# Longer filler runs, a third set of key and query slots, and new instruction orders in a two-stage feed-forward and attention kernel

## The chip, the cores and the metric

The kernel runs on the 8 cores of one Trainium2 chip. Each core works on 2 of the 16 sequences and reads all weights; the cores do not talk to each other. The metric is the device time in microseconds of the slowest core.

## The reference

Three blocks follow each other on x of 16 x 512 x 256 in fp32:

```
x = x + 0.5 * ffn(layernorm(x))
x = x + attn(layernorm(x))
x = x + 0.5 * ffn(layernorm(x))
...
def fp4_quant_dequant(x):          # blocks of 16 along the last dimension
    scale = max(max(abs(xb)) / 6, 1e-12)
    idx = searchsorted(_MID, abs(xb / scale))
    return _GRID[idx] * sign(xb) * scale
...
gate, y = fp4_linear(x, w_gate), fp4_linear(x, w_up)      # 256 -> 704
ffn = fp4_linear(silu(gate) * y, w_down)                  # 704 -> 256
...
attn: 16 heads of 16, q = k = v = x, causal, softmax, no projections
```

fp4_linear quantizes both its operands in blocks of 16 to the values 0, 0.5, 1, 1.5, 2, 3, 4, 6 times a scale.

## The kernel before

Each core has 1024 rows of x, 8 tiles of 128. The feed-forward stage runs twice over them, so its tiles are numbered 0 to 15, and pairs of tiles 0 to 7; attention stands between tile 7 and tile 8. The whole of x, all weights and all intermediates stay in SBUF.

The work of each engine is a list written out by hand: TENSOR_ORDER, VECTOR_ORDER, SCALAR_ORDER and GPSIMD_ORDER name each step as stage:number, and the engine issues the steps in exactly that order, each after waiting on semaphores for what it needs. PSUM_ORDER says for each of 8 banks which steps use it one after the other. So an order that puts a step early makes everything behind it on that engine wait for it.

The stages are these. Weights (ten parts, w_...): VectorE finds the block maxima (w_top, w_den, w_rs), GpSimd scales (w_norm), ScalarE takes magnitudes (w_mags), VectorE rounds to the grid (w_grid_y, w_grid_code), GpSimd scales back (w_quant), TensorE transposes (w_turn), and each fp32 value is split into a high part (w_hi) and the remainder (w_sub, w_lo). Rows of x go the same way by pairs of tiles: ln_stats, ln_var, ln_pow, rstd, center, x_top, x_den, x_rc, x_norm, x_mags, x_grid_y, x_grid_code, x_quant, turn_x, x_hi, x_lo. Each tile then has three chunks of columns: gate_up (six products, on TensorE), gate (silu, on ScalarE) and h_mul (VectorE); the tile's 704 hidden columns are quantized by h_top, h_den, h_rs, h_norm, h_mags, h_grid_y, h_grid_code and h_quant, turned by turn_h, h_hi, h_sub and h_lo, multiplied by down, and added by add_y. gate_up:3 to gate_up:5 belong to tile 1, gate_up:12 to tile 4, which is the first of pair 2.

Attention runs over 8 groups G of 4 heads: groups 0 to 3 are the first sequence of the core, 4 to 7 the second. attn_stats, attn_var, attn_pow, attn_rstd, ln_apply and values normalize a sequence; turn_q, q_hi and q_lo put q, transposed and split in two parts, into qT, which holds one sequence. copy_slots(G) copies the heads of a group from qT into slots by six DMAs on SyncE's queue, so that high and low parts lie under each other; score multiplies them, exps is the exponential, mask sets zeros, pv multiplies by the values and a column of ones, o_copy, turn_o, rsum and context bring the result back to rows, and add puts it on x. A group has 8 scores and 8 exps and 4 pv. The slots have two sides in turn, so copy_slots(G) waits until the scores of group G-2 are done, and q_hi:2, which overwrites qT, waits for all copies of groups 0 to 3.

warm:n is a run of WARM[n] filler products of 128 x 128 by 128 x 512 in bf16, on a constant tile, whose result nobody reads.

Of the kernel before, what the change touches and what calls it, by code (L numbers as in the profile page):

```python
# [17 lines left out]
F32 = mybir.dt.float32  # L18
# [26 lines left out]
    pv:11 turn_o:1 score:27 score:28 pv:12 score:29 score:30 score:31 pv:13 turn_o:2 pv:14 pv:15 score:32  # L45
    score:33 score:34 turn_o:3 score:35 score:36 warm:5 score:37 pv:16 score:38 score:39 score:40 pv:17
    score:41 pv:18 score:42 pv:19 score:43 score:44 turn_o:4 score:45 score:46 score:47 pv:20 score:48
    score:49 pv:21 score:50 score:51 pv:22 score:52 pv:23 pv:24 score:53 score:54 turn_o:5 pv:25 score:55
    score:56 score:57 score:58 pv:26 score:59 pv:27 score:60 score:61 pv:28 score:62 score:63 pv:29 turn_o:6
    pv:30 turn_x:4 pv:31 turn_x:5 turn_o:7 gate_up:24 gate_up:25 gate_up:26 gate_up:27 gate_up:28 gate_up:29  # L50
    gate_up:30 gate_up:31 gate_up:32 gate_up:33 gate_up:34 turn_h:8 turn_x:6 gate_up:35 h_sub:8 gate_up:36
    gate_up:37 gate_up:38 down:8 turn_h:9 turn_h:10 gate_up:39 h_sub:9 gate_up:40 h_sub:10 down:9 down:10
    turn_x:7 gate_up:41 turn_h:11 gate_up:42 gate_up:43 gate_up:44 gate_up:45 gate_up:46 gate_up:47
    turn_h:12 h_sub:11 turn_h:13 h_sub:12 down:11 down:12 h_sub:13 turn_h:14 turn_h:15 down:13 h_sub:14
# [3 lines left out]
    ln_stats:0 ln_var:0 w_top:0 x_top:0 rstd:0 w_top:1 w_den:0 w_den:1 x_den:0 w_rs:0 x_rc:0 ln_stats:1
    w_top:2 w_rs:1 w_den:2 w_grid_y:0 w_top:3 w_grid_code:0 w_den:3 w_top:4 x_top:1 w_den:4 w_grid_y:1
    ln_var:1 w_grid_code:1 x_grid_y:0 w_rs:2 x_grid_code:0 w_rs:3 w_rs:4 w_top:5 w_top:6 w_den:5 rstd:1  # L60
    w_rs:5 x_den:1 w_grid_y:2 w_top:7 w_grid_code:2 w_grid_y:3 x_lo:0 w_grid_code:3 w_den:6 w_den:7 x_rc:1
    w_rs:6 w_rs:7 w_grid_y:4 w_grid_y:5 w_grid_code:4 w_grid_code:5 w_grid_y:6 h_mul:0 w_grid_code:6
    w_grid_y:7 x_grid_y:1 w_grid_code:7 x_grid_code:1 ln_stats:2 h_mul:1 w_grid_y:8 ln_var:2 w_grid_y:9
    x_top:2 w_grid_code:8 w_grid_code:9 h_mul:2 x_lo:1 h_top:0 x_top:3 h_den:0 h_mul:3 h_rs:0 h_mul:4 rstd:2
    h_mul:5 x_den:2 h_top:1 h_grid_y:0 x_rc:2 h_grid_code:0 x_den:3 h_grid_y:1 x_rc:3 h_grid_code:1 h_mul:6
    x_grid_y:2 h_mul:7 x_grid_code:2 x_grid_y:3 h_mul:8 x_grid_code:3 h_den:1 h_top:2 h_rs:1 h_den:2 h_rs:2
    h_mul:9 x_lo:2 h_mul:10 h_grid_y:2 h_mul:11 h_grid_code:2 add_y:0 h_top:3 h_grid_y:3 h_mul:12
    h_grid_code:3 h_grid_y:4 h_grid_y:5 h_mul:13 h_grid_code:4 h_den:3 h_mul:14 h_rs:3 h_top:4 h_grid_code:5
    h_mul:15 h_grid_y:6 h_grid_y:7 h_grid_code:6 h_grid_code:7 h_mul:16 x_lo:3 h_mul:17 h_den:4 h_top:5
    h_rs:4 h_den:5 h_rs:5 add_y:1 h_grid_y:8 h_mul:18 h_grid_code:8 h_grid_y:9 h_grid_y:10 h_grid_code:9  # L70
    h_grid_y:11 h_grid_code:10 h_grid_code:11 add_y:2 add_y:3 attn_stats:0 h_mul:19 attn_var:0 h_mul:20
# [1040 lines left out]
```

## Time and profile before

| What | Value |
|---|---|
| Median of 2 runs | 220.89 us (218.1 to 223.67) |
| The profiled execution's own time | 219.33 us |
| Its span on the slowest core (core 0) | 217.6 us |
| Spans of all cores | 214.2 to 217.6 us |
| TensorE busy in matmuls | 190.8 us (88%) |
| VectorE busy | 151.4 us (70%) |
| ScalarE busy | 139.5 us (64%) |
| GpSimd busy | 113.5 us (52%) |
| DMA queue of SyncE | 10.56 MB |

A busy share is a mean over the whole span, and the kernel has stages with different limits, so the table alone does not say what bounds it. Matmul records overlap each other, as they are pipelined: the distance from one start to the next is what one costs when the engine is full. The time of a run is that of the slowest core and has a small part outside the span.

### The profile page before, as it was taken

Reading aid. Unit: us, or ns where it says so; the run is one execution under the profiler, and the core shown is the slowest. Engines: PE = TensorE matmul, PEld = TensorE weight load, DVE = VectorE, ACT = ScalarE, POOL = GpSimd, SP = SyncE. Lnnn points to the kernel's source line nnn. Section 1 sums busy time; section 2 is a strip of 40 time slices with the busy share of each in tenths; the row PEclk is TensorE's granted clock in tenths of the full one; section 3 lists DMA queues with packets and bytes.
Section 4 is the critical chain, followed back from the end, with each engine's and each line's share of the span. In section 5 each row is a group of like instructions: output and inputs, shape, how many; then the busy total and the mean of one; then the engine's idle time right before and its main releaser. Section 6 shows DMA issues by size and latency. Waiting matters only on the chain.

```text
span 217.6 us, 3931 instructions; the slowest of 8 cores (214.2 to 217.6 us)
## 1 busy us (share of the span) xinstructions
PE 190.8 (88%) x1232; PEld 138.6 (64%) x1232; DVE 151.4 (70%) x408; ACT 139.5 (64%) x269; POOL 113.5 (52%) x120
## 2 busy tenths in 40 slices
...
GB/s 123 220 241 8 0 0 2 3 0 0 3 2 2 0 3 71 163 57 147 46 102 92 158 44 137 108 47 2 0 3 0 2 0 24 51 0 0 53 24 48
DMA packets 6335, 10.79 MB, mean 50 GB/s; under 512 B 1068, under 2 KB 4524, under 8 KB 6316
## 3 DMA queue, kind: packets, MB, share of 16 engines
q1 hardware_dynamic: 6316, 10.56, 25.0%
...
## 4 chain that ended last, share of the span: by engine, by line
PE 38%; issue 14%; POOL 13%; DVE 12%; DMA 11%; SPq 5%; ACT 5%; POOLq 1%; ACTq 0%; DVEq 0%
PE psum L860 6%; DMA slots<-qT 6%; PE psum L846 5%; DMA area<-in_L_ffn_w_up 4%; SPq L526 4%; POOL h_q L595 4%; PE psum L790 4%; PE psum L791 4%; PE psum L792 4%; POOL h_n L589 3%; PE psum L823 3%; PE psum L824 2%; POOL x_q L583 2%; PE psum L826 2%; POOL area L560 2%
## 5 line engine op out<-in xcount | busy, mean ns | idle before, releaser
L710 ACT ACTIVATE area<-psum 128x1024 f32<-128x1024 f32 (+3 forms) x64 | 40.8, 708 | 12.2 <-PE psum L846 11.8
L790 PE MATMUL psum<-gu_hi,xT_hi 128*128 128x480 f32 (+1 forms) x96 | 38.1, 397 | 0.3 <-issue 0.2
L791 PE MATMUL psum<-gu_lo,xT_hi 128*128 128x480 f32 (+1 forms) x96 | 36.5, 381 | 0.0
L792 PE MATMUL psum<-gu_hi,xT_lo 128*128 128x480 f32 (+1 forms) x96 | 36.5, 380 | 0.0
L675 ACT ACTIVATE silu<-psum,gate_scale 128x240 f32<-128x240 f32 (+1 forms) x48 | 21.8, 454 | 22.4 <-PE psum L792 22.2
L595 POOL TENSOR_TENSOR h_q<-h_code,h_den 128x704 f32<-128x704 bf16 x16 | 22.1, 1389 | 24.0 <-DVE h_code L1006 24.0
L602 POOL TENSOR_SCALAR_AFFINE_SELECT area<-area 128x512 f32<-128x512 f32 x32 | 20.2, 638 | 24.8 <-ACT area L710 24.7
L589 POOL TENSOR_TENSOR h_n<-h,h_rs 128x704 f32<-128x704 f32 x16 | 22.1, 1391 | 15.7 <-DVE h_rs L993 15.7
L823 PE MATMUL psum<-dn_hi,hT_hi 128*128 128x256 f32 x96 | 27.4, 288 | 0.5 <-ACT hT_hi L694 0.5
L846 PEld LDWEIGHTS psum<-slots 48*128 48x128 f32 x128 | 12.0, 202 | 23.9 <-issue 17.7
L824 PE MATMUL psum<-dn_lo,hT_hi 128*128 128x256 f32 x96 | 26.8, 281 | 0.0
L860 PE MATMUL psum<-area,vext 128*32 128x512 f32 (+3 forms) x256 | 26.3, 492 | 0.4 <-DVE ctxo L1069 0.3
L846 PE MATMUL psum<-slots 48*128 48x512 f32 (+3 forms) x128 | 22.5, 414 | 4.2 <-DMA slots<-qT 3.7
L975 DVE SCALAR_TENSOR_TENSOR h<-psum,gate_scale,silu 128x240 f32<-128x240 f32 (+1 forms) x48 | 21.2, 451 | 3.8 <-ACT silu L675 2.1
L826 PE MATMUL psum<-dn_hi,hT_lo 128*128 128x256 f32 x80 | 22.5, 281 | 0.0
L790 PEld LDWEIGHTS psum<-gu_hi,xT_hi 128*128 128x128 f32 x96 | 18.3, 191 | 3.2 <-issue 0.6
L792 PEld LDWEIGHTS psum<-gu_hi,xT_lo 128*128 128x128 f32 x96 | 18.3, 191 | 2.6
L791 PEld LDWEIGHTS psum<-gu_lo,xT_hi 128*128 128x128 f32 x96 | 18.4, 191 | 2.1
L998 DVE SCALAR_TENSOR_TENSOR h_y<-psum,h_n 128x352 f32<-128x352 f32 x32 | 15.8, 518 | 5.1 <-ACT psum L682 5.0
L687 ACT ACTIVATE hT_hi<-psum 128x768 fp32r<-128x768 f32 x16 | 12.8, 813 | 10.2 <-PE psum L802 8.0
L823 PEld LDWEIGHTS psum<-dn_hi,hT_hi 128*128 128x128 f32 x96 | 18.1, 188 | 1.8 <-ACT hT_hi L694 1.1
L824 PEld LDWEIGHTS psum<-dn_lo,hT_hi 128*128 128x128 f32 x96 | 18.1, 188 | 0.0
...
## 6 DMA issues: line engine op xcount, KB each, us to landing
...
```

The costliest lines, as they stand in the source:

```text
L589: pool.tensor_tensor(blocks(h_n[:, i % 2, :]), blocks(h[:, i % 2, :]), per_block(h_rs[:, i % 2, :], HB), ALU.mult).then_inc(q["h_norm"], 1)
L595: pool.tensor_tensor(blocks(h_q[:, i % 2, :]), blocks(h_code[:, i % 2, :]), per_block(h_den[:, i % 2, :], HB), ALU.mult).then_inc(q["h_qua ...
L675: act.activation(silu[:, n % NC, 0:cols], bank("gate_up", n)[:, 0:cols], ACT.Silu, scale=gate_factor(i)).then_inc(q["silu"], 1)
L710: act.activation(prob[kt][:, 2 * hp:2 * hp + 2, :], two_banks("score", n)[:, :, 0:S - kt * P], ACT.Exp, scale=float(HD) ** -0.5).then_inc( ...
L790: pe.matmul(both, hi[:, k, :], gu_hi[:, k, w], start=(k == 0), stop=False)
L791: pe.matmul(both, hi[:, k, :], gu_lo[:, k, w], start=False, stop=False)
L792: mm = pe.matmul(both, lo[:, k, :], gu_hi[:, k, w], start=False, stop=(k == KD - 1))
L823: pe.matmul(y, hi[:, k, :], dn_hi[:, k, :], start=(k == 0), stop=False)
L824: mm = pe.matmul(y, hi[:, k, :], dn_lo[:, k, :], start=False, stop=(k == NI - 1))
L826: pe.matmul(y, lo[:, k, :], dn_hi[:, k, :], start=False, stop=False)
L846: mm = pe.matmul(two_banks("score", n)[:, hh, 0:S - kt * P], keyT[rows, G % 2, hp, kt * P:(kt + 1) * P], queryT[rows, G % 2, hp, kt * P:S] ...
L860: mm = pe.matmul(attn_o(G)[32 * j:32 * j + 32, kt * P:S], vext[:, G // NG, kt, head_of(G % NG, j), :], prob[kt][:, j, :], start=(kt == 0), ...
```

## The change

- WARM has eleven entries instead of six, and warm:0 has 63 products instead of 17. warm:1 to warm:6 stand between the steps of the first weights and the first tile, warm:7 behind the h_sub:1 of the first stage, warm:8 ahead of turn_h:6 near the end of the first stage, warm:9 at the end of attention and warm:10 ahead of down:14. The former warm:5 (2 products) between the scores of group 4 is gone.
- slots has three sides (SIDES). copy_slots(G) waits for the scores of group G-3, there is a semaphore for each side, and score waits on that of its side.
- All four orders and the order of the banks are written anew. The steps and their number are otherwise the same.

The lines of code:

```
-    17, 2, 2, 3, 6, 2
+    63, 2, 2, 3, 2, 2, 1, 4, 3, 1, 1
...
+    SIDES = 3
...
-        slots = sb("slots", [P, 2, 2, 2, S], F32R)
+        slots = sb("slots", [P, 2, SIDES, 2, S], F32R)
...
-        copied = [sem(f"copied{side}") for side in range(2)]
+        copied = [sem(f"copied{side}") for side in range(SIDES)]
...
-                if G > 1:
-                    sp.wait_ge(at["scores"], 2 * TPS * (G - 1))
+                if G >= SIDES:
+                    sp.wait_ge(at["scores"], 2 * TPS * (G - SIDES + 1))
...
-                    for side in range(2):
-                        act.wait_ge(copied[side], 16 * COPIES * 2)
+                    for side in range(SIDES):
+                        act.wait_ge(copied[side], 16 * COPIES * len(range(side, NG, SIDES)))
...
-                pe.wait_ge(copied[G % 2], 16 * COPIES * (G // 2 + 1))
+                pe.wait_ge(copied[G % SIDES], 16 * COPIES * (G // SIDES + 1))
```

Of the orders, the beginning and the stretch into attention on TensorE:

```
-    warm:0 w_turn:0 warm:1 w_sub:0 warm:2 w_turn:1 turn_x:0 w_sub:1 warm:3 w_turn:2 gate_up:0 w_turn:3
-    w_sub:2 w_sub:3 w_turn:4 w_turn:5 w_sub:4 gate_up:1 w_sub:5 w_turn:6 w_turn:7 gate_up:2 turn_x:1 w_sub:6
-    gate_up:3 gate_up:4 gate_up:5 w_turn:8 gate_up:6 w_sub:7 w_sub:8 w_turn:9 gate_up:7 gate_up:8 gate_up:9
-    w_sub:9 turn_h:0 gate_up:10 h_sub:0 turn_x:2 gate_up:11 down:0 gate_up:12 gate_up:13 gate_up:14
...
-    turn_q:1 gate_up:23 h_sub:5 down:4 down:5 turn_h:6 h_sub:6 warm:4 score:0 score:1 score:2 down:6 score:3
-    score:4 pv:0 score:5 score:6 score:7 pv:1 turn_h:7 score:8 pv:2 h_sub:7 pv:3 score:9 score:10 turn_o:0
-    down:7 score:11 score:12 score:13 pv:4 score:14 score:15 score:16 score:17 score:18 pv:5 score:19 pv:6
-    pv:7 score:20 score:21 turn_q:2 score:22 turn_q:3 score:23 pv:8 score:24 pv:9 score:25 pv:10 score:26
...
+    warm:0 w_turn:0 warm:1 w_turn:1 w_sub:0 warm:2 w_sub:1 warm:3 turn_x:0 warm:4 w_turn:2 warm:5 w_turn:3
+    gate_up:0 w_sub:2 w_sub:3 w_turn:4 w_sub:4 warm:6 w_turn:5 gate_up:1 w_sub:5 gate_up:2 gate_up:3
+    gate_up:4 turn_x:1 w_turn:6 w_turn:7 gate_up:5 gate_up:6 gate_up:7 gate_up:8 gate_up:9 gate_up:10
+    w_sub:6 w_sub:7 w_turn:8 gate_up:11 w_turn:9 w_sub:8 turn_h:0 w_sub:9 turn_h:1 h_sub:0 h_sub:1 warm:7
+    down:0 turn_x:2 down:1 gate_up:12 gate_up:13 gate_up:14 turn_h:2 turn_h:3 turn_x:3 h_sub:2 gate_up:15
+    h_sub:3 down:2 down:3 gate_up:16 gate_up:17 gate_up:18 gate_up:19 gate_up:20 turn_h:4 gate_up:21 h_sub:4
+    gate_up:22 gate_up:23 turn_q:0 turn_q:1 down:4 turn_h:5 h_sub:5 warm:8 turn_h:6 down:5 h_sub:6 score:0
+    score:1 score:2 down:6 turn_h:7 score:3 pv:0 h_sub:7 score:4 score:5 pv:1 score:6 down:7 score:7 score:8
+    score:9 score:10 pv:2 pv:3 score:11 score:12 pv:4 score:13 score:14 score:15 pv:5 score:16 score:17
+    turn_o:0 turn_q:2 pv:6 turn_q:3 score:18 score:19 pv:7 pv:8 score:20 score:21 score:22 pv:9 score:23
```

On GpSimd and VectorE, the beginning:

```
-    ones:0 consts:0 ln_pow:0 w_norm:0 x_norm:0 w_norm:1 w_quant:0 ln_pow:1 w_quant:1 x_quant:0 w_norm:2
-    w_norm:3 w_norm:4 w_norm:5 w_quant:2 w_quant:3 w_norm:6 x_norm:1 w_quant:4 w_quant:5 w_norm:7 w_quant:6
-    x_quant:1 ln_pow:2 w_quant:7 h_norm:0 x_norm:2 x_norm:3 h_quant:0 x_quant:2 x_quant:3 h_norm:1 h_norm:2
+    ones:0 consts:0 ln_pow:0 w_norm:0 w_norm:1 ln_pow:1 w_norm:2 w_norm:3 w_norm:4 x_norm:0 w_quant:0
+    w_quant:1 w_norm:5 x_quant:0 w_quant:2 w_quant:3 w_quant:4 w_norm:6 w_quant:5 x_norm:1 w_quant:6
+    x_quant:1 w_norm:7 h_norm:0 h_norm:1 w_quant:7 ln_pow:2 h_quant:0 h_quant:1 x_norm:2 h_norm:2 x_quant:2
...
+    ln_stats:0 ln_var:0 w_top:0 x_top:0 rstd:0 w_top:1 w_den:0 w_den:1 w_rs:0 w_rs:1 ln_stats:1 w_top:2
+    ln_var:1 w_den:2 x_den:0 w_rs:2 w_top:3 w_grid_y:0 w_den:3 w_top:4 w_rs:3 w_top:5 w_den:4 w_den:5 w_rs:4
+    w_grid_y:1 x_rc:0 w_grid_code:0 w_grid_code:1 w_grid_y:2 w_rs:5 w_grid_y:3 x_grid_y:0 w_grid_y:4
+    x_grid_code:0 w_grid_code:2 w_top:6 w_grid_code:3 w_den:6 w_grid_code:4 x_lo:0 w_rs:6 x_top:1 rstd:1
...
+    w_grid_code:9 ln_var:2 h_mul:6 h_mul:7 h_mul:8 h_grid_y:0 h_grid_y:1 h_grid_code:0 h_mul:9 h_grid_code:1
+    h_grid_y:2 h_grid_y:3 h_grid_code:2 h_grid_code:3 rstd:2 h_mul:10 x_den:2 x_den:3 x_rc:2 h_top:2
+    h_mul:11 h_den:2 h_top:3 h_rs:2 x_grid_y:2 h_den:3 x_grid_code:2 h_rs:3 x_rc:3 h_grid_y:4 h_grid_y:5
+    add_y:0 h_grid_code:4 h_grid_code:5 x_lo:2 h_grid_y:6 h_grid_y:7 h_grid_code:6 add_y:1 x_grid_y:3
```

In ScalarE's order q_hi:2 and q_hi:3 stand behind exps:17 (before behind exps:23), and x_mags:4 and x_mags:5 behind exps:61 and exps:63 (before behind exps:46 and exps:61). In GpSimd's order x_quant:4 and x_quant:5 stand behind mask:31. values:0 stands ahead of ln_apply:0 on VectorE, before behind it. Further back, down:9 moves behind gate_up:41 (before gate_up:40) and down:10 behind gate_up:47 (before gate_up:40).

## Rows read from the trace of the kernel before

**Rows 1.** List of cores: span from first to last instruction, mean granted TensorE clock
```profile
core 0: 217.6 us, clock 0.937
...
core 3: 214.2 us, clock 0.952
```

**Rows 2.** Stretches of core 0: length, busy PE, PEld, DVE, ACT, POOL, clock, DMA
```profile
6.70:11.00 4.30, 0.00 (x0) 0.00 (x0) 4.13 (x17) 0.00 (x1) 1.09 (x2) 1.00 1.03 220
11.00:15.60 4.60, 0.00 (x0) 0.00 (x0) 4.10 (x11) 2.51 (x5) 3.10 (x3) 0.51 1.02 259
...
40.00:50.00 10.00, 10.00 (x56) 8.51 (x55) 9.81 (x30) 7.92 (x21) 7.05 (x7) 1.00 0.00 0
...
120.00:125.00 5.00, 3.20 (x33) 1.84 (x30) 1.38 (x3) 1.34 (x3) 1.66 (x3) 0.87 1.02 155
125.00:130.00 5.00, 5.00 (x21) 1.63 (x21) 2.72 (x13) 4.20 (x7) 3.20 (x5) 0.50 0.36 52
```

**Rows 3.** Timeline of core 0 up to 35 us: start, length, engine, operation, idle before
```profile
1.52 5.16 PE L875 MATMUL psum<-idle_work 128*128 128x512 bf16 x17 [1.52 <-DVE idle_work L1073]
...
4.06 2.13 PEld L875 LDWEIGHTS psum<-idle_work 128*128 128x128 bf16 x10 [0.28 <-issue]
...
9.90 1.06 POOL L560 TENSOR_TENSOR area<-area,w_rs 120x512 f32<-120x512 f32 x1 [4.04 <-DVE w_rs L900]
...
15.65 1.03 PE L735 MATMUL psum<-ident,area 120*128 120x120 f32 x4 [8.97 <-POOL area L565]
...
34.70 0.44 PE L790 MATMUL psum<-gu_hi,xT_hi 128*128 128x448 f32 x1 [0.17 <-issue]
```

**Rows 4.** Timeline of core 0 in the first feed-forward, VectorE and TensorE
```profile
51.84 0.68 DVE L968 TENSOR_TENSOR xT_lo<-psum,xT_hi 128x512 fp32r<-128x512 f32 x1
...
53.43 0.38 PE L790 MATMUL psum<-gu_hi,xT_hi 128*128 128x480 f32 x1
53.65 0.38 PE L791 MATMUL psum<-gu_lo,xT_hi 128*128 128x480 f32 x1
...
79.20 1.04 PE L835 MATMUL psum<-ident,xn 128*128 128x128 f32 x8
```

**Rows 5.** The chain of waits around the slot copies: start, length, what
```profile
83.32 0.73 SPq L526
...
86.70 4.58 DMA slots<-qT
...
109.31 4.13 DMA slots<-qT
...
115.49 0.58 SPq L526
...
123.31 1.24 PE psum L846 x5
```

**Rows 6.** Timeline of core 0 in attention, TensorE and ScalarE
```profile
104.58 1.06 PE L860 MATMUL psum<-area,vext 128*32 128x512 f32 x8
...
127.93 1.93 PE L860 MATMUL psum<-area,vext 128*32 128x512 f32 x8
...
155.13 0.48 PE L790 MATMUL psum<-gu_hi,xT_hi 128*128 128x480 f32 x1
...
113.54 1.09 ACT L702 ACTIVATE qT<-psum 128x512 fp32r<-128x512 f32 x2 [1.36 <-DMA slots<-qT]
...
123.85 3.84 ACT L710 ACTIVATE area<-psum 128x1024 f32<-128x1024 f32 x5 [3.66 <-PE psum L846]
```

**Rows 7.** Slot copies (line 526) issued from 83 to 92, then from 106 to 114
```profile
DMA to landing us min/median/max: 3.4/4.7/5.5
...
DMA to landing us min/median/max: 3.3/3.9/4.1
```

**Rows 8.** Groups of instructions of the page: busy, mean ns of one, idle before
```profile
L710 ACT ACTIVATE area<-psum 128x1024 f32<-128x1024 f32 (+3 forms) x64 | 40.8, 708 | 12.2 <-PE psum L846 11.8
...
L998 DVE SCALAR_TENSOR_TENSOR h_y<-psum,h_n 128x352 f32<-128x352 f32 x32 | 15.8, 518 | 5.1 <-ACT psum L682 5.0
```

More of the change, by code:

```diff
@@ L45 @@
[L45 to L54, printed above, removed]
@@ L56 @@
+    turn_h:14 turn_h:15 down:13 h_sub:14 h_sub:15 warm:10 down:14 down:15
 """
 VECTOR_ORDER = """
[L58 to L71, printed above, removed]
@@ new lines @@
+    x_grid_code:0 w_grid_code:2 w_top:6 w_grid_code:3 w_den:6 w_grid_code:4 x_lo:0 w_rs:6 x_top:1 rstd:1
+    w_grid_y:5 x_den:1 w_grid_code:5 x_rc:1 w_grid_y:6 w_top:7 w_grid_code:6 w_den:7 ln_stats:2 w_grid_y:7
+    x_grid_y:1 w_grid_code:7 x_grid_code:1 x_top:2 x_top:3 w_rs:7 h_mul:0 h_mul:1 h_mul:2 h_mul:3 h_top:0
+    x_lo:1 h_mul:4 h_den:0 w_grid_y:8 h_mul:5 w_grid_code:8 h_top:1 h_rs:0 h_den:1 w_grid_y:9 h_rs:1
+    w_grid_code:9 ln_var:2 h_mul:6 h_mul:7 h_mul:8 h_grid_y:0 h_grid_y:1 h_grid_code:0 h_mul:9 h_grid_code:1
@@ new lines @@
+    attn_rstd:0 h_den:5 values:0 h_mul:18 h_mul:19 h_mul:20 h_rs:5 h_top:6 ln_apply:0 h_den:6 h_mul:21
+    h_rs:6 h_grid_y:10 h_grid_y:11 h_grid_code:10 h_grid_code:11 q_lo:0 q_lo:1 h_grid_y:12 h_grid_y:13
+    h_grid_code:12 h_grid_code:13 add_y:4 h_mul:22 h_mul:23 h_top:7 h_den:7 h_rs:7 add_y:5 h_grid_y:14
+    h_grid_y:15 h_grid_code:14 h_grid_code:15 add_y:6 add_y:7 attn_stats:1 attn_var:1 o_copy:0 attn_rstd:1
+    ln_apply:1 values:1 rsum:0 context:0 q_lo:2 q_lo:3 o_copy:1 rsum:1 o_copy:2 context:1 rsum:2 context:2
@@ L144 @@
-    """,
-    """
-    warm:2 w_mags:5 w_turn:4 gate_up:2 w_turn:8 x_mags:2 gate_up:10 gate_up:12 turn_h:1 turn_h:2 h_mags:9
-    turn_h:4 turn_q:1 h_mags:15 down:6 pv:0 turn_o:0 pv:4 score:24 pv:12 turn_o:3 warm:5 pv:16 turn_o:4
-    pv:20 score:55 score:58 score:61 turn_o:6 gate_up:26 h_mags:17 turn_h:8 h_mags:20 turn_h:10 turn_x:7
-    h_mags:26 turn_h:12 h_mags:30 turn_h:14
-    """,
-    """
-    w_turn:0 w_mags:3 w_mags:7 w_turn:6 gate_up:6 turn_h:0 h_mags:3 turn_h:1 down:1 down:2 gate_up:22 down:4
@@ L169 @@
[L169 to L175 removed]
+    warm:0 w_turn:1 warm:5 w_turn:4 gate_up:2 w_mags:8 gate_up:9 w_turn:8 x_mags:2 down:1 turn_h:2 h_mags:9
@@ new lines @@
+    gate_up:21 down:4 down:5 score:2 score:4 score:9 score:12 score:15 turn_q:2 pv:8 score:29 score:32
+    score:34 turn_o:3 score:45 score:48 score:50 pv:24 pv:28 gate_up:26 gate_up:32 gate_up:36 down:8
+    h_mags:22 down:9 gate_up:44 gate_up:47 h_mags:29 h_mags:30 turn_h:14
+    """,
+    """
+    x_mags:0 warm:3 w_turn:2 w_turn:5 gate_up:4 gate_up:7 gate_up:10 turn_h:1 h_mags:7 turn_h:2 h_mags:8
+    gate_up:19 gate_up:23 h_mags:14 score:2 score:4 down:7 score:9 score:12 score:15 turn_o:0 score:19
@@ new lines @@
+    turn_x:5 gate_up:30 gate_up:34 gate_up:37 turn_h:9 turn_h:10 h_mags:26 turn_h:12 down:12 turn_h:15
+    """,
+    """
+    w_mags:3 w_turn:3 x_mags:1 w_turn:6 w_turn:9 warm:7 turn_x:2 gate_up:14 down:2 gate_up:20 h_mags:11
+    h_mags:13 turn_h:6 score:1 score:3 score:5 score:7 score:10 score:13 score:16 turn_q:3 score:22 score:25
+    score:27 score:30 score:35 score:37 score:39 score:41 score:43 score:46 score:49 score:52 score:55
+    score:58 score:61 score:63 turn_o:7 gate_up:29 h_mags:17 turn_h:8 x_mags:7 gate_up:40 h_mags:24
@@ new lines @@
+    """
+    w_mags:1 warm:1 warm:2 w_mags:5 warm:6 gate_up:1 gate_up:5 gate_up:8 h_mags:2 turn_h:0 h_mags:5
+    gate_up:13 turn_h:3 gate_up:17 turn_h:4 turn_q:1 turn_h:5 score:0 turn_h:7 score:6 score:8 score:11
+    score:14 score:17 score:18 score:20 score:23 score:26 score:28 score:31 score:33 score:36 score:38
+    score:40 score:42 score:44 score:47 turn_o:4 score:51 score:53 score:56 score:59 score:62 warm:9
+    gate_up:24 x_mags:6 turn_x:6 h_mags:18 gate_up:39 gate_up:41 gate_up:43 turn_h:11 turn_h:13 down:14
```

151 lines of the change are left out of this document (73 added, 78 removed).

## The prediction

> **What bounds the kernel now.** I read the list of cores first [rows 1]: the slowest core spans 217.6 us, core 3 214.2 us, and the slowest also has the lower granted clock, so some of the time is clock. Next the busy time by stretches, engine by engine [rows 2]. The reader should see three regimes. Until about 35 us TensorE waits for the chain of weights and first tile, which runs through VectorE and GpSimd. From 40 us on TensorE is busy 10.00 of 10 at full clock, with VectorE close behind (9.81): the feed-forward stages are bound by TensorE. In between lies attention, and there is a hole: from 120 to 125 us TensorE is busy 3.20 of 5 and ScalarE 1.34 of 5, and after it, from 125 to 130, TensorE is busy 5.00 of 5 at a granted clock of 0.50, the lower of its two levels, 1.2 GHz.
>
> The chain of waits says what the hole is [rows 5]. The last slot copy of group 3 goes out at 109.31 and lands 4.13 us later; only then may ScalarE write the next sequence's q at 113.54 [rows 6], because q_hi:2 waits for all copies that read the old one. q_lo:2 and q_lo:3 follow, SyncE issues the copy for group 4 from 115.49, it has landed 7.8 us later, and score:32 starts at 123.31. ScalarE sat 3.66 us idle before exps:32 [rows 6].
>
> Times below are those of the profiled execution: 219.33 us, 1.7 over its span of 217.6; the median of the runs shown, 220.89, is 1.6 above it. The marks are: first slot copy issued 83.32, first score 8.0 us later at 91.33 (86.70 + 4.58 of landing; I call it S), score:32 at S+32.0, first product of the second feed-forward at 155.13 = S+63.8 [rows 4 to 6].
>
> **The change, part by part.**
>
> *The fillers at the start.* 17 products become 63. The 17 took 5.16 us, the last ten of them 2.13, so 0.213 each, and the first seven 0.43, since the clock rose in between [rows 3]. 63 take 7 x 0.43 + 56 x 0.213 = 14.9 us and end at 16.4. All of TensorE's list stands behind them, so: when does real work come? The new GpSimd order puts w_quant:0 behind five w_norm and x_norm:0. VectorE gets the fourth weight part at 13.1 and must then do, at 0.6 us a large step, 0.3 a reciprocal and 0.1 to 0.2 a small one, w_top:3, w_grid_y:0, w_top:4, w_rs:3, w_top:5, w_rs:4, w_grid_y:1 and x_rc:0: 4.3 us, to 17.4. Then x_norm:0 and w_quant:0 at 1.06 us each [rows 3]: first transpose at about 19.7 instead of 15.65. So the fillers delay nothing and leave TensorE idle 3.3 us; before, the clock stood at 1.00 for 4.3 us of idleness and then at 0.51 [rows 2]. I take it that it mostly holds. If it falls, each TensorE hop of the chain costs half a microsecond more, 1 to 2 us in all.
>
> *The new orders of the first stage.* Going on in the same way through the new lists: the steps of the first tile and of the weight parts come in batches, gate_up:0 starts about as now, gate_up:1 at 30.0, gate_up:2 at 32.2 (before 34.70, [rows 3]). That is 2.5 us ahead, of which 1.7 is owed, since w_turn:6, w_turn:7, w_sub:6 and turn_x:1 stood ahead of gate_up:5 and now stand behind gate_up:4. Then the new order gives back more than the rest. VectorE is full until 50 us [rows 2], and its new list puts h_mul:10 and 11, h_top:3, h_den:3, h_rs:3, eight half-tile grid steps (0.52 each, 0.43 start to start, [rows 8]) and add_y:0 ahead of x_lo:2, less one pair of x grid steps: 0.8 + 0.8 + 0.4 + 8 x 0.43 + 0.4 - 1.2 = 4.6 us. x_lo:2, at 51.84 before, comes at about 56.8, and gate_up:12 at 57.9 instead of 53.43 [rows 4]. Against that TensorE has by then done turn_h:1, h_sub:1 and down:1 as well, 3.1 us. Net: 1.3 us behind. From there to turn_q:0 TensorE is full: twelve gate_up of six products 0.22 apart [rows 4], 1.30 each, three turn_h at 0.65, three h_sub at 0.34, turn_x 0.6, two down at 2.05 = 23.3 us, so turn_q:0 at 81.2 (before 79.20; 0.65 of this is that gate_up:23 now precedes it and turn_h:5 follows). The way from turn_q:0 to the first copy gets shorter: values:0 (four VectorE steps, 1.5 us) stood between ln_apply:0 and q_lo:0 and now stands ahead of ln_apply:0; 2.5 us instead of 4.1. First copy at 83.7 by this sum, which leaves out every semaphore hop; I take 84.3: **+1.0 us**, bounds -2 and +5 (all 4.6 us of the VectorE work come through).
>
> *The third slot set.* It costs no instruction: the copies stay 48, of 0.6 us issue each. In SyncE's queue the wait of copy_slots(2) goes, so its six issues follow group 1's at once; copy_slots(3) waits for the scores of group 0, not of group 1. In the new TensorE order score:7 stands behind down:7. From S: three scores 0.9, down:6 2.05, turn_h:7, score:3, pv:0, h_sub:7, scores 4 and 5, pv:1, score:6, down:7: 9.1 us. Group 3's copy goes out at S+9.2 and lands 7.4 us on: S+16.6 (before S+22.1, [rows 5]). Who waits behind it: q_hi:2 in ScalarE's order, now behind exps:17 (before exps:23), and all exponentials behind that. ScalarE reaches it at S+15.9: eighteen exponentials (64 take 40.8 us, [rows 8], 5.1 a group, 4.8 back to back), h_hi:7, h_lo:7, and 1.6 us for score:7. turn_q:2 needs ln_apply:1, which needs down:7 (S+9.0, before S+12.2): the add, 1.8 us of moments, 1.0 of GpSimd's power behind mask:4, three small steps, 1.6 of ln_apply: S+15.3. So q_hi:2 at S+16.8, q_lo:3 done S+18.8 (before S+24.1), group 4 landed 7.8 us on, **score:32 at S+27.2 instead of S+32.0: -4.8 us**. What is late next is TensorE: a group is 1.9 of scores, 2.75 of pv (1.06 the widest, [rows 6]) and 0.6 of turn_o, 5.2 us; four groups less the pv and turn_o left over, with 5.5 for down and turn_h and 1.3 for turn_q, make 25.5. So the gain can't pass 6.5; I keep -3 to -6.5.
>
> *One rule weighed.* With two groups' twelve copies in the queue a copy took 4.7 us to land at the median, with one group's six 3.9 [rows 7]. The Trainium skill (DMA: Bandwidth & Descriptors, Queues, rings and completion order) says that each DMA engine consumes the descriptors of a ring in ring order; by that, group 2's copies behind group 1's delay nothing ahead of them, and by the rows they could cost 0.8 us. The sum has neither, as group 1 followed group 0 before too.
>
> *The second half of attention.* From score:32 to gate_up:24 there were 31.8 us, in which ScalarE needed 22.5 (four groups of 4.8, six centers, x_mags). The rest was TensorE at the lower clock: a widest pv took 1.93 us where it took 1.06 [rows 6]. With no long hole before score:32 the clock should stay up. TensorE then needs 4 x 5.2 + 3.0 left over = 23.8, I allow 1.2 us of stalls, and the end takes 3.8 us instead of 3.2, since x_quant:4, x_mags:5 and x_quant:5 now stand behind the last mask or exponential: **28.8, -3.0 us**, bounds -0.5 (the clock falls again) and -4.5.
>
> *Second feed-forward.* Same work; down:9 and down:10 move behind gate_up:41 and gate_up:47, so the last gate_up comes 2 us sooner and the tail has as much more to do. 0, bounds -2 and +2. The small fillers (1 to 4 products) stand where TensorE waits.
>
> **Sum:** +1.0 - 4.8 - 3.0 = -6.8 from 219.33: **212.5 us**. The cores with the higher clock gain less in the second half, but they start from up to 3.4 us less [rows 1], and end near the same time.
>
> **The rivals.**
> 1. *The start eats the gain.* VectorE's list is the new wait: x_lo:2 late by 5 to 6 us, TensorE idle between 48 and 57, stalls again before turn_q:0. For it: VectorE is full there [rows 2]. Against it: gate_up:2 comes earlier. Attention starts 5 us later and then gives 5 to 6: 218 to 220.
> 2. *The wait moves.* turn_q:2 stands ahead of score:18; if ln_apply:1 is late, TensorE blocks there instead of before score:32, and the clock falls there. For it: turn_q:2 has 0.3 us to spare in my sum. The gain is 2 to 3 in all: 216.5 to 217.
> 3. *Slower.* The batched first stage leaves TensorE idle over 4 us between turn_h:0 and gate_up:12, and the clock falls in a stage that TensorE bounds. Place: 48 to 60 us. Price: 5 us of waiting, 5 us for a following 10 us at half clock, 2 at the start; attention gives back 6 at most: 225. It decides once h_quant:0 ends later than some 51 us.
> 4. *The change doesn't do what it says:* the clock falls in spite of the fillers between 16.4 and 19.7. It costs 1 to 2 us and lies in the range.
>
> **How the numbers follow.** Forecast (208 to 216, rival 4 in it): 0.60. Rival 1: 0.14. Rival 2: 0.13. Rival 3: 0.10. Better than 208: 0.03. The range holds the forecast's bounds and the two middle rivals: 206.5 to 219.5. Two per cent of 219.33, about what a measurement here can tell from no change, is 4.4 us: faster is below 215, slower above 223.7. Faster 0.63, same 0.26, slower 0.11.
>
> **What would show it.** Right: first transpose near 19.7 and the 63 products over by 17; gate_up:12 near 58; score:32 at 27 after the first; clock at 1.00 from 120 to 155. Wrong: TensorE busy well under 5 of 5 between 60 and 80 (rival 1), idle ahead of turn_q:2 (rival 2), a clock of 0.50 between 48 and 65 (rival 3). It fails most likely by the first term, worked through four lists by hand.

## The result and the profile after

The kernel after takes 213.62 us at the median, 211.81 at the least in 11 runs, against 220.89 before (10 runs). Every ratio here leaves out executions in which one die was disturbed, so that this one is not 213.62 to 220.89: it is 0.9773 with a 95% interval of [0.9726, 0.9821]. The gain is 1.8 to 2.7%. The profiled execution took 213.62 us, 1.5 over its span. The forecast was 212.5 in 206.5 to 219.5.

The list of cores of the kernel after answers to [rows 1]:

```profile
core 0: 208.9 us, clock 1.000
...
core 5: 207.9 us, clock 1.000
core 6: 211.4 us, clock 0.992
core 7: 212.1 us, clock 0.984
```

Six cores span 207.7 to 209.5 us at full clock, two are 2 to 4 us longer at a lower one, and the longest sets the time. So there are two things to explain: what the six gained, and what the two lost.

The stretches of core 0 of the kernel after (length, busy PE, PEld, DVE, ACT, POOL, clock, DMA share and GB/s) answer to [rows 2]:

```profile
6.70:11.00 4.30, 4.30 (x22) 1.94 (x21) 3.89 (x17) 0.19 (x1) 1.50 (x2) 1.00 1.00 229
11.00:15.60 4.60, 4.60 (x23) 2.10 (x22) 4.60 (x16) 2.36 (x6) 3.44 (x5) 1.00 0.97 272
...
40.00:50.00 10.00, 9.63 (x52) 7.49 (x50) 9.61 (x32) 8.13 (x21) 8.86 (x7) 1.00 0.01 2
...
60.00:80.00 20.00, 20.00 (x125) 18.25 (x124) 16.75 (x48) 11.51 (x24) 6.83 (x7) 1.00 0.01 2
...
120.00:125.00 5.00, 4.68 (x48) 2.07 (x48) 1.32 (x3) 3.94 (x7) 2.64 (x4) 1.00 1.03 153
125.00:130.00 5.00, 4.82 (x50) 2.08 (x48) 1.13 (x3) 4.25 (x7) 2.47 (x4) 1.00 1.02 151
```

The hole at 120 us is gone, and with it the clock of 0.50 behind it. The timeline of core 7, the slowest, in the start and the first feed-forward answers to [rows 3, 4]:

```profile
1.52 15.61 PE L877 MATMUL psum<-idle_work 128*128 128x512 bf16 x63 [1.52 <-DVE idle_work L1075]
...
18.15 0.60 PE L737 MATMUL psum<-ident,area 120*128 120x120 f32 x4 [1.01 <-issue]
...
30.42 0.45 PE L792 MATMUL psum<-gu_hi,xT_hi 128*128 128x448 f32 x1 [0.68 <-issue]
...
54.84 0.68 DVE L970 TENSOR_TENSOR xT_lo<-psum,xT_hi 128x512 fp32r<-128x512 f32 x1
...
55.88 0.38 PE L792 MATMUL psum<-gu_hi,xT_hi 128*128 128x480 f32 x1
...
78.83 1.03 PE L837 MATMUL psum<-ident,xn 128*128 128x128 f32 x8
```

Core 0 in attention answers to [rows 6] (S is the start of score:0, 90.37 there): q_hi:2 at 108.22, score:32 at 118.04, that is S+27.7, a widest pv in 1.06 us where before it took 1.93, gate_up:24 at 147.33:

```profile
108.22 1.19 ACT L704 ACTIVATE qT<-psum 128x512 fp32r<-128x512 f32 x2
...
118.04 0.50 PE L848 MATMUL psum<-slots 48*128 48x512 f32 x2
...
122.25 1.06 PE L862 MATMUL psum<-area,vext 128*32 128x512 f32 x8 [0.32 <-POOL area L604]
...
147.33 0.49 PE L792 MATMUL psum<-gu_hi,xT_hi 128*128 128x480 f32 x1
```

The chain of waits of core 7 answers to [rows 5]:

```profile
81.83 0.74 SPq L528
...
85.19 5.87 DMA slots<-qT
91.11 1.54 PE psum L848 x6
...
107.26 3.91 DMA slots<-qT
```

The first copy's last piece lands 5.87 us after its issue, where it was 4.58 before. S comes 9.3 us after the issue of the first copy on cores 6 and 7, and 7.9 to 8.05 us after it on the other six and on all eight of before. The stretches of core 0, then of core 7, around it:

```profile
88.00:91.00 3.00, 1.49 (x13) 1.02 (x11) 2.15 (x5) 2.69 (x5) 0.47 (x2) 1.00 1.04 156
91.00:96.00 5.00, 5.00 (x41) 3.37 (x37) 0.42 (x1) 4.50 (x6) 2.05 (x3) 1.00 1.04 160
```

```profile
88.00:91.00 3.00, 0.29 (x2) 0.00 (x0) 2.13 (x5) 2.74 (x5) 0.79 (x1) 0.94 1.06 158
91.00:96.00 5.00, 4.89 (x22) 4.26 (x23) 0.00 (x0) 2.64 (x3) 1.23 (x2) 0.50 1.04 157
```

Core 7 waits 1.3 us longer (2.8 against 1.5), falls to the lower level (1.2 GHz) and does 22 products in the next 5 us where core 0 does 41.

Slowest core against slowest core (core 0 before, core 7 after), the 5.5 us (217.6 less 212.1) are: first copy 83.32 to 81.83, -1.5; copy to S 8.0 to 9.3, +1.3; S to score:32 32.0 to 30.3, -1.7 (27.7 on core 0); score:32 to gate_up:24 31.8 to 29.2, -2.6; from there to the end 62.5 to 61.5, -1.0.

### The profile page after: what moved, and what is told of

Same layout as the page of the kernel before. It is cut to its first block, busy times and chain, and to the rows that moved or that the text cites. A ratio compares the mean times of both kernels' runs of the same rounds, so it can differ in the third digit from the quotient of the medians.

```text
span 212.1 us, 4033 instructions; the slowest of 8 cores (207.7 to 212.1 us)
## 1 busy us (share of the span) xinstructions
PE 196.2 (92%) x1284; PEld 142.9 (67%) x1284; DVE 150.8 (71%) x408; ACT 139.0 (66%) x269; POOL 113.0 (53%) x120
## 4 chain that ended last, share of the span: by engine, by line
PE 52%; DVE 10%; ACT 10%; DMA 8%; POOL 8%; issue 5%; SPq 4%; ACTq 0%; DVEq 0%; POOLq 0%
PE psum L792 7%; PE psum L793 6%; PE psum L794 6%; PE psum L825 5%; PE psum L862 5%; PE psum L826 5%; DMA slots<-qT 5%; PE psum L848 4%; PE psum L828 4%; DMA area<-in_L_ffn_w_up 4%; ACT area L712 3%; PE psum L802 3%; SPq L528 3%; DVE h L977 2%; POOL area L567 2%
## 5 line engine op out<-in xcount | busy, mean ns | idle before, releaser
L792 PE MATMUL psum<-gu_hi,xT_hi 128*128 128x480 f32 (+1 forms) x96 | 37.4, 389 | 0.8 <-issue 0.7
L597 POOL TENSOR_TENSOR h_q<-h_code,h_den 128x704 f32<-128x704 bf16 x16 | 22.2, 1388 | 18.3 <-DVE h_code L1008 16.9
L825 PE MATMUL psum<-dn_hi,hT_hi 128*128 128x256 f32 x96 | 28.6, 299 | 0.3 <-ACT area L712 0.2
L826 PE MATMUL psum<-dn_lo,hT_hi 128*128 128x256 f32 x96 | 27.7, 290 | 0.0
L848 PE MATMUL psum<-slots 48*128 48x512 f32 (+3 forms) x128 | 21.1, 391 | 3.7 <-DMA slots<-qT 2.8
L862 PE MATMUL psum<-area,vext 128*32 128x512 f32 (+3 forms) x256 | 23.1, 442 | 1.4 <-POOL area L604 1.1
L1014 DVE SCALAR_TENSOR_TENSOR x<-psum,x 128x256 f32<-128x256 f32 x16 | 6.7, 417 | 24.6 <-PE psum L826 24.6
L877 PE MATMUL psum<-idle_work 128*128 128x512 bf16 x84 | 21.9, 406 | 1.5 <-DVE idle_work L1075 1.5
L828 PE MATMUL psum<-dn_hi,hT_lo 128*128 128x256 f32 x80 | 23.2, 290 | 0.0
L977 DVE SCALAR_TENSOR_TENSOR h<-psum,gate_scale,silu 128x240 f32<-128x240 f32 (+1 forms) x48 | 20.3, 450 | 2.9 <-ACT silu L677 2.1
L825 PEld LDWEIGHTS psum<-dn_hi,hT_hi 128*128 128x128 f32 x96 | 18.9, 197 | 2.0 <-issue 1.4
```

Source lines behind the costliest of these rows:

```text
L597: pool.tensor_tensor(blocks(h_q[:, i % 2, :]), blocks(h_code[:, i % 2, :]), per_block(h_den[:, i % 2, :], HB), ALU.mult).then_inc(q["h_qua ...
L792: pe.matmul(both, hi[:, k, :], gu_hi[:, k, w], start=(k == 0), stop=False)
L825: pe.matmul(y, hi[:, k, :], dn_hi[:, k, :], start=(k == 0), stop=False)
L826: mm = pe.matmul(y, hi[:, k, :], dn_lo[:, k, :], start=False, stop=(k == NI - 1))
L828: pe.matmul(y, lo[:, k, :], dn_hi[:, k, :], start=False, stop=False)
L848: mm = pe.matmul(two_banks("score", n)[:, hh, 0:S - kt * P], keyT[rows, G % SIDES, hp, kt * P:(kt + 1) * P], queryT[rows, G % SIDES, hp, k ...
```

## The experiments

Each ratio is to runs of the kernel before on the same chip: the first four kernels shared one chip (before: 219.92 us), the next four another (220.34), the last four a third (218.21). Ratios of one chip are compared first; a comparison across chips says less. "The mark" of a step is the time at which it starts in the trace.

**1. The new orders with two slot sets.**

```
-    SIDES = 3
+    SIDES = 2
```

> The changed kernel (all new orders and fillers) with two slot sides instead of three, so the copy of group 2 waits for the scores of group 0 and that of group 3 for those of group 1. Theory (the third set is what brings score:32 forward): group 3's copy goes out about 5 us later, ScalarE stops behind exps:17 until it lands, score:32 comes at S+32 or later instead of S+27.2, the clock falls behind the hole; 219 to 222 us, about as before or slower. Rival (the new orders bring it, the slots not): within 1.5 us of the changed kernel, 213 to 215.

Measured: 228.26 us, 1.0305 [1.0211, 1.0398], slower than the 219 to 222 expected. Score:32 comes 35.3 to 38.6 us after S; on core 1, where it is 35.3 (S at 89.85), the next score follows 3.2 us behind it. Its timeline at score:32, and a stretch from there on:

```profile
125.18 0.79 PE L848 MATMUL psum<-slots 48*128 48x512 f32 x2 [2.25 <-DMA slots<-qT]
```

```profile
125.00:130.00 5.00, 4.82 (x26) 2.04 (x30) 0.68 (x2) 1.79 (x2) 0.70 (x1) 0.50 0.69 139
```

The orders of attention are made for the third set; with two sets the kernel is 3% slower than the one before. The late first landing is there too, on 2 of 8 cores, so it does not come from the early copies of group 2.

**2. The third set with the orders of before.** The kernel before with all edits of SIDES and its own orders, fillers and banks:

```
+    SIDES = 3
...
-                if G > 1:
-                    sp.wait_ge(at["scores"], 2 * TPS * (G - 1))
+                if G >= SIDES:
+                    sp.wait_ge(at["scores"], 2 * TPS * (G - SIDES + 1))
```

> The kernel before with three slot sides and nothing else. Theory (slots and orders need each other): group 3's copy is issued after score:7, lands near S+13, but q_hi:2 stands behind exps:23 and turn_q:3, so it can come only 1 to 1.5 us sooner; the hole before score:32 shrinks from 3.7 us of ScalarE idleness to about 2.3; 217 to 219 us on the scale where before is 219.3. Rival (the slots alone bring the gain): 212 to 214.

Measured: 0.9729 [0.9639, 0.9819], from two executions alone. The mark moved as reckoned, S+30.3 to S+30.6 instead of S+31.8 to S+32.1, but the gain is several times that, and by time it is as large as that of the whole change (0.9773). In the profiled execution core 0 spans 217.7 us and the others 210.1 to 214.5, so I read core 4. Its timeline ahead of score:32, and then that of core 4 of the kernel before:

```profile
120.21 0.90 PE L847 MATMUL psum<-slots 48*128 48x512 f32 x6 [1.32 <-DMA slots<-qT]
```

```profile
122.75 1.54 PE L846 MATMUL psum<-slots 48*128 48x512 f32 x6 [1.76 <-DMA slots<-qT]
```

TensorE waits 1.32 instead of 1.76 us and keeps its clock: the same six products take 0.90 instead of 1.54 us. From S to gate_up:24 core 4 takes 58.1 us where it took 62.4; 1.3 of this is the earlier mark, 3.0 come behind it. What I had left out was the clock.

**3. The start of before.** Orders, fillers (17, 2, 2, 3, 6) and banks of before up to score:0, those of after from there on, three sets.

> Orders, fillers and banks of the kernel before up to the first score (17 fillers, old first stage), those of the changed kernel from the first score on, three sides. Theory (the start brings nothing, the gain is all from the first score on): within 1 us of the changed kernel, 212.5 to 214.5. Rival (the 63 fillers and the new first stage bring part of it): 216 us or more.

Measured: 211.94 us, 0.9657 [0.9579, 0.9736]. The 46 more fillers and the new first stage bring nothing here: turn_q:0 stands at 77.8 us in the mean of the eight cores, in the kernel after at 79.0, and the first copy goes out at 82.0 in both. First copy to S is 8.0 on all eight, so what this kernel has over the kernel after by the marks is that no core's first copy is late. Against run 2 it has the new orders from score:0 on: score:32 at S+27.5 to S+28.8, and from gate_up:24 to the end 61.5 us instead of 62.4. By time the two are not told apart.

**4. Seven fillers ahead of score:0,** while TensorE waits for the first copy:

```
+                if n == 0:
+                    wait_free(pe, "score", n)
+                    for _ in range(7):
+                        pe.matmul(two_banks("score", 0)[:, 0, :], idle_work[:, 0:P], idle_work[:, :], start=True, stop=True)
                 pe.wait_ge(copied[G % SIDES], 16 * COPIES * (G // SIDES + 1))
-                wait_free(pe, "score", n)
+                if n:
+                    wait_free(pe, "score", n)
```

> The changed kernel with 7 filler products more, directly ahead of score:0, where TensorE is idle 1.5 to 2.8 us. Theory (the slowest core is one whose first slot copy lands over a microsecond late, after which its clock falls): no core shows a clock of 0.984 in this stretch, the slowest core comes down by 1.5 to 3 us to 209 to 210.5, the time to 211 to 212. Rival (the late copy itself, not the clock, makes the slow cores): the slow cores stay 1.3 us above the others, time 213 or more.

Measured: 211.41 us, 0.9614 [0.9556, 0.9672]. Core 1, whose first wait of 1.33 us is among the longest, and the stretch behind it:

```profile
90.61 0.92 PE L853 MATMUL psum<-slots 48*128 48x512 f32 x6 [1.33 <-DMA slots<-qT]
```

```profile
91.00:96.00 5.00, 5.00 (x40) 3.49 (x37) 0.42 (x1) 4.16 (x5) 0.69 (x2) 1.00 1.04 153
```

The mean clock is 0.998 to 1.000 on all cores, and they span 208.5 to 209.7. But S is now late on all eight, 8.7 to 9.3 us behind the first copy. So of the two losses of a late core, 3.7 us on core 7 of the kernel after, the clock had been the larger; why the copy lands late was still open.

**5. Eight fillers ahead of score:32 in the kernel before,** two sets and its own orders (the edit of 4, with `n == 32` and 8 products).

> The kernel before, two slot sets and its own orders, with eight filler products put ahead of score:32, after its score bank is free and ahead of its wait for the third group's copy. It takes the clock apart from the earlier copy. If TensorE's idle stretch ahead of score:32 is what brings the lower clock of the second half (0.5 to 0.8 between 125 and 140 us in the kernel before), then score:32 stays at 31.8 to 32.0 us behind score:0, the clock stays at 1.00 there, and score:32 to gate_up:24 takes 27.5 to 29.5 us instead of 29.9 to 31.8: ratio 0.985 to 0.99, some 217 us. Rival A, the lower clock is off the path (ScalarE's exponentials bound the second half): 0.995 to 1.005 at full clock. Rival B, the fillers themselves delay score:32 or sit behind the bank's release: slower, 1.00 to 1.01.

Measured: 215.70 us, 0.983 [0.9758, 0.9901]; score:32 at S+31.9 to S+32.1 as before, and from there to gate_up:24 28.0 to 28.4 us on six cores, 30 on two. Core 4 of the kernel before, then of this one:

```profile
120.00:125.00 5.00, 3.24 (x27) 1.89 (x26) 1.37 (x3) 1.41 (x2) 1.14 (x2) 0.77 1.06 157
125.00:130.00 5.00, 4.67 (x23) 1.63 (x22) 2.98 (x13) 4.04 (x8) 3.46 (x5) 0.54 0.20 31
```

```profile
120.00:125.00 5.00, 4.31 (x27) 2.15 (x24) 1.37 (x3) 2.51 (x4) 1.45 (x3) 1.00 1.03 151
125.00:130.00 5.00, 5.00 (x48) 1.71 (x46) 3.84 (x18) 4.93 (x10) 3.45 (x5) 1.00 0.38 60
```

No step up to score:32 comes earlier against S, and on six cores 2 to 3 us are gained behind it: this isolates the clock as a term of its own.

**6. Seventeen fillers at the start of the kernel after.**

```
-    63, 2, 2, 3, 2, 2, 1, 4, 3, 1, 1
+    17, 2, 2, 3, 2, 2, 1, 4, 3, 1, 1
```

> The kernel after with 17 fillers at the start, as before, instead of 63; all else as it is. My theory, the start is bound by the weight preparation on VectorE, ScalarE and GpSimd: the first transpose moves from 18 us back to 14 to 15 us and nothing behind it moves, gate_up:1 and turn_q:0 within 0.5 us, ratio to the kernel before 0.975 to 0.98 as for the kernel after. Rival A, the long run of fillers holds the clock for the weights' transposes: without it the clock falls to 0.5 between 12 and 25 us and turn_q:0 comes 1 to 2 us later, ratio 0.982 to 0.987. Rival B, the fillers delay the first transpose on the path: turn_q:0 comes 0.5 to 1.5 us sooner, 0.970 to 0.974.

Measured: 214.81 us, 0.9784 [0.9686, 0.9883], which by time alone fits all three. The marks tell that my theory was wrong. The first transpose does not return to 14 to 15 us; it comes at 17.2 to 18.7, since the new orders, not the fillers, hold it. turn_q:0 comes at 80.5 in the mean (79.7 to 81.3), 1.5 us after that of the kernel after (79.0). Rival A holds:

```profile
1.52 6.01 PE L877 MATMUL psum<-idle_work 128*128 128x512 bf16 x17 [1.52 <-DVE idle_work L1075]
17.18 1.03 PE L737 MATMUL psum<-ident,area 120*128 120x120 f32 x4 [9.64 <-POOL area L567]
```

Four transposes take 1.03 us here where they took 0.60 with the 63. Besides, score:32 comes at S+28.5 to S+29.1 on seven of the eight cores; see "The late landing".

**7. The second feed-forward's orders of before,** from gate_up:24 on, in the kernel after.

> The kernel after with the orders, fillers and banks of the kernel before from gate_up:24 on; up to there unchanged. By the marks the second feed-forward takes 61.6 us after against 62.5 before on core 0. My theory now: its new order is worth 0.7 to 0.9 us, and this kernel is that much slower than the kernel after: gate_up:24 to the end 62.3 to 62.5 us, ratio to the kernel before 0.980 to 0.982. What I had predicted, no effect: 61.6 us and 0.977.

Measured: 213.97 us, 0.9753 [0.9632, 0.9875]: not told apart by time. From gate_up:24 to the end it is 62.14 to 62.25 us on the eight cores, against 61.50 to 61.60 in the kernel after. The new order is worth 0.65 us.

**8. Old start and seven fillers:** kernel 3 with the edit of 4.

> The combination: up to the first score the orders, fillers and banks of the kernel before, behind it those of the kernel after, three slot sets, and seven fillers ahead of score:0 while TensorE waits for the first copy. My theory, the old start loses nothing and the fillers keep the clock at 1.00 at the attention's start: 210.5 to 211.5 us, ratio 0.955 to 0.962, level with or 0.5 us under the kernel after with the seven fillers alone. Rival, the old start's clock of 0.96 to 0.97 comes from its own idle stretches at 15 to 50 us and the fillers ahead of score:0 add nothing to it: as the run with the old start alone, 0.965 or above.

Measured: 215.43 us, 0.983 [0.9728, 0.9932]. I expected 210.5 to 211.5; by its ratio, on another chip, it is slower than kernel 3. S comes 8.4 us after the copy on all eight cores, as the six products of warm:4 stand just ahead in the old start, the seven come on top of them and end after the landing. And core 2, the slowest, waited 1.04 us ahead of score:32 and had the lower clock from 120 to 130 us. The wait is for a late copy of group 4 ("The late landing"). Its score:32, and the stretch behind it:

```profile
120.48 0.79 PE L853 MATMUL psum<-slots 48*128 48x512 f32 x2 [1.04 <-DMA slots<-qT]
```

```profile
120.00:130.00 10.00, 9.52 (x54) 3.69 (x58) 1.37 (x3) 4.59 (x8) 2.64 (x4) 0.51 0.84 122
```

**The late landing.** The DMA view of the stretch from 86 to 88 us, core 7 and then core 0 of the kernel after, shows what differs (queue, kind: packets, MB, share of 16 engines):

```profile
q1 hardware_dynamic: 117, 0.32, 96.1%
q8 instruction: 1, 0.02, 4.7%
```

```profile
q1 hardware_dynamic: 133, 0.36, 97.4%
```

A packet of instructions, 0.18 MB in 11 over the span or 16 KB each, took 4.7% of 16 engines for 2 us, that is one DMA engine for 1.5 us. By the marks it goes with TensorE's instructions: on core 7 it comes every 11 to 26 us, and with 46 fillers fewer (run 6) it stands at 73.9 and 99.1 on core 4 where it stood at 66.7 and 90.4.

The same happens at the next long wait, that of score:32 for the copies of group 4. In runs 3, 6 and 8 twelve cores have such a packet 2.5 to 3.4 us after the first of these six copies was issued; on eleven of them the last lands 8.5 to 9.2 us after that issue, on the other cores of these runs 7.6 to 8.0. Core 2 of run 8 is one (8.8 us), and so are seven cores of run 6. Not every packet does it: in run 1 five packets came 5.8 to 6.7 us after that issue, and the copies landed after 7.4 to 7.6 us.

**9. Seven narrow products more at the start,** which take next to no time but move TensorE's instructions on:

```
                 wait_free(pe, "warm", n)
+                if n == 0:
+                    for _ in range(7):
+                        pe.matmul(bank("warm", n)[:, 0:64], idle_work[:, 0:P], idle_work[:, 0:64], start=True, stop=True)
```

> The kernel after with seven products of 64 columns more ahead of its first filler run; they take next to no time, but every TensorE instruction behind them moves on by seven products in the instruction stream. The DMA view shows one 16 KB packet of instructions (queue 8) every 14 to 24 us, and in 32 cores of four kernels with the new first stage the first copy landed 8.7 to 9.3 us after its issue just where such a packet falls between 86 and 88 us (12 cores), and 8.0 us after it where it falls later (20 cores). My theory: this packet delays the copy and hence score:0, and its place is set by the number of TensorE instructions ahead. Then it falls at 86 to 87 us on all 8 cores, as in the run with seven fillers ahead of score:0, the first score comes 8.7 us or more after the copy on 6 to 8 cores, the clock falls behind it on most, and the kernel takes 214 to 217 us, ratio 0.975 to 0.99. Rival, the late landing is some other disturbance of the DMA: 0 to 3 cores late and 0.977 as for the kernel after.

(The count in this text is wrong: in the four kernels it was 14 late cores and 18 others.) Measured: all eight cores have the packet at 86 to 88 us, and on all eight S comes 8.95 to 9.44 us after the copy. 213.24 us, 0.9793 [0.9753, 0.9834], a little under the 214 to 217 expected and level with run 12 on the same chip, because there the slowest core is a late one already. Core 4, with the longest wait:

```profile
90.75 1.54 PE L848 MATMUL psum<-slots 48*128 48x512 f32 x6 [2.98 <-DMA slots<-qT]
```

**10. Fifty fillers at the start and seven ahead of score:0,** six fewer in all than in the kernel after.

> The kernel after with seven fillers ahead of score:0 and 50 instead of 63 at the start, six products fewer in all. My theory of the instruction packet: it falls behind 90 us on most cores instead of 86 to 87, the first score comes 8.4 us or less after the copy's issue, instead of 8.7 to 9.3 with 63, and the end is 0.5 to 0.9 us earlier: 210 to 211 us, ratio 0.953 to 0.96. Rival A, the copy's landing is not tied to it: first score at 8.7 to 9.3, ratio 0.961. Rival B, with 50 the clock falls ahead of the first transpose, and turn_q:0 is 0.5 to 1 us later: 0.962 to 0.966.

Measured: the packet falls at 89 us or later on all eight cores, and S is 8.0 to 8.1 us after the copy on all eight; clock at 1.00 behind it. The time is 212.25 us, 0.9752 [0.9713, 0.9792], and not 210 to 211, because rival B holds too: with 50 TensorE is idle 2.4 to 4.0 us ahead of the first transpose, the clock falls around it on six of the eight cores, and turn_q:0 comes at 79.6 in the mean, against 78.7 in run 12. Core 0:

```profile
1.52 13.68 PE L882 MATMUL psum<-idle_work 128*128 128x512 bf16 x49 [1.52 <-DVE idle_work L1080]
18.16 1.03 PE L737 MATMUL psum<-ident,area 120*128 120x120 f32 x4 [2.95 <-POOL area L567]
```

**11. The old start with 47 fillers** (kernel 3 with 17 made 47).

> The run with the old start (orders before up to score:0, orders after from there, three slot sets) with 47 fillers at the start instead of 17. With 17 the clock is 0.5 to 0.9 between 10 and 35 us and turn_q:0 comes at 76.9 to 78.9 us; the new first stage with 17 has turn_q:0 at 79.7 to 81.3 and with 63 at 78.0 to 80.1, so that the fillers are worth 1.0 to 1.5 us there. If they are worth the same with the old orders, turn_q:0 comes at 76 to 77.5 us and the kernel takes 209.5 to 211 us, ratio 0.95 to 0.96: the old orders of the first stage are then the better ones. Rival, with the old orders the start is bound by the weights' preparation on VectorE, ScalarE and GpSimd and the clock doesn't matter: turn_q:0 as with 17, ratio 0.965.

Measured: 211.36 us (210.59 to 211.66), 0.9707 [0.9677, 0.9738]. turn_q:0 at 77.9 us in the mean, as with 17 (77.8): the rival holds, the fillers bring nothing with the old orders. No core has a packet of instructions between 86 and 88 us, and S is 7.9 to 8.2 us behind the copy on all. The first copy goes out at 82.0 in the mean, in run 12 at 81.7, so its lead over run 12 does not come from the start.

**12. The kernel after again,** unchanged, on the chip of 9 to 11.

> The kernel after, unchanged, beside the three others on the same chip. 0.974 to 0.98 of the kernel before; one to three cores with a late first copy (over 8.5 us) and a lower clock behind it, and these are the longest. If the seven fillers ahead of score:0 are worth what the earlier run showed, the variant with 50 and seven is 1.5 to 2.5% below this one.

Measured: 213.41 us (211.62 to 214.57), 0.9793 [0.9744, 0.9843]. Four cores late (9.0 to 9.6 us), just those four with the packet between 86 and 88 us. Cores 2 and 6, whose copy landed in time after a wait of 1.6 us, lost the clock too. Against expectation the gap to run 10 is 0.5%, not 1.5 to 2.5: what the fillers ahead of score:0 give, the missing ones at the start take in part (turn_q:0 0.9 us later). Run 11 is the best of these four, 1.0% under run 12, and so under the kernel before and the kernel after; run 4 had the lowest ratio, on another chip.

## Why the prediction was right, and where not

The mechanism held: an earlier copy of group 4, a shorter hole and the clock kept behind it. The time was 1.1 us off, and that it was so near is luck. On core 7, which sets the time, the five stretches changed by -1.5, +1.3, -1.7, -2.6 and -1.0 us, where +1.0, 0, -4.8, -3.0 and 0 were predicted. The errors, -2.5, +1.3, +3.1, +0.4 and -1.0, with -0.2 outside the span, nearly cancel; the third lies outside its own bounds of -3 to -6.5, since the clock fell there. Core 0, which kept its clock, would have given 210.4 us. By the prediction's own steps:

*The fillers at the start.* 63 end at 17.1 on core 7 (predicted 16.4), first transpose at 17.7 to 19.3 on the eight cores (19.7), clock kept. They delay it by little or nothing: with 17 (run 6) it comes at 17.9 in the mean, with 63 at 18.3. But TensorE was idle 0.05 to 1.9 us between the two and not 3.3, so the case that the step judged, a clock that holds over 3.3 us of idleness, did not arise. Run 10 had stretches of 2.4 to 4.0 us there, and the clock fell on six of eight cores.

*The orders of the first stage: +1.0 predicted, -0.4 measured.* The first copy comes at 82.0 in the mean of the cores, before at 82.4. The term was mis-sized by 1.4 us. Its steps: gate_up:2 at 30.4, not 32.2; x_lo:2 at 54.8, not 56.8, and gate_up:12 at 55.9, not 57.9; turn_q:0 at 78.8 on core 7, not 81.2. So the 2 us arise ahead of gate_up:2, where I had added VectorE steps in a row, and stay to the end of the stage. The kernel before and runs 6 and 11 show how it nets: the new orders alone cost more (turn_q:0 at 80.5 in the mean with 17 fillers, against 78.3 in the kernel before and 77.8 in run 3, whose start is the same), and 63 fillers give 1.5 of that back through the clock. A change with two parts that I had priced together was a loss of 2.2 and a gain of 1.5 in turn_q:0; the shorter way from turn_q:0 to the copy, 3.0 instead of 4.1 us (2.5 was predicted, and 0.6 put back for hops), repays 1.1.

*The third slot set: score:32 at S+27.2 predicted, at S+27.7 measured* on core 0, with q_hi:2 at S+17.9 instead of S+16.8: -4.3 instead of -4.8, inside its bounds (-1.7 on core 7, outside them). The prediction's sum has a slip here: q_lo:3 done at S+18.8 and 7.8 us more give S+26.6, not S+27.2. From q_hi:2 to score:32 it is 9.8 us in both kernels, so the slip hid half of the 1.1 us by which q_hi:2 was late. Runs 1 and 2 show that the mark needs both, the set and the orders: the set alone moves score:32 to S+30.4, the orders alone put it at S+35.3 or later. By time the set alone, with the old orders, is level with the whole change (0.9729, from two executions, to 0.9773), and the prediction gave it no price of its own. The cores say why: six cores of run 2 span 210.1 to 211.7 us and six of the kernel after 207.7 to 209.5, so the rest of the change is worth some 2 us on these, which its two late cores, at 211.4 and 212.1, take back.

*The rule weighed.* The slot copies issued from 81 to 86.5 us, row of core 0 of the kernel after, answer to [rows 7]:

```profile
DMA to landing us min/median/max: 3.4/4.1/4.7
```

First copy to S stays at 8.0 on all eight cores of runs 2 and 3, with three sets: group 2's copies behind it delayed nothing. By the ring order of the Trainium skill (DMA: Bandwidth & Descriptors, Queues, rings and completion order), the trace agrees.

*The second half: 28.8 predicted, 29.3 measured* (118.04 to 147.33), so -2.5 on core 0 and not -3.0. The clock stays up, as the step said; where the 0.5 us more arise I did not trace. Run 5 has the clock's part by itself.

*Second feed-forward: 0 predicted, -0.65 measured* (run 7), and 0.9 on the profiled core 0.

*What no step had: the first score.* I took the 8.0 us from copy to S as fixed. On some cores it became 9.3, and the clock fell in the longer wait; by the sum of marks core 7 is 3.7 us longer than the mean of the six others. This is a case of the rivals' kind, a clock that falls in a hole that was not there, but at a place that I had not named. It hides in the total because the start was 1.4 us better than reckoned and the second feed-forward 0.65, and because the prediction is counted from core 0 before, whose first copy was late (83.32 against a mean of 82.4).

Of the rivals none occurred: TensorE is 20.00 of 20 busy from 60 to 80, no idleness ahead of turn_q:2, clock 1.00 from 48 to 65. Rival 1 has a trace: x_lo:2 comes 3.0 us later than before, and TensorE is idle 0.8 of the 9 us from 48 to 57 on core 7, where the kernel before had no idleness.
